# Clearing the sums on ScalarE, and reordering the starts of three gather-scatter sweeps of a graph network

### What does this kernel compute?

```python
deg = maximum(segment_sum(ones, dst), 1.0);  deg_isqrt = deg ** -0.5
x = layernorm(x + mean_over_edges(edge_attr_16, dst))                      # L0, "l0"
def rgcn(x, W, root, bias):                                                # L1, twice: "l1a", "l1b"
    out = x @ root + bias
    for r in range(8):
        mask = edge_type_8 == r
        s = segment_sum(x[src] * mask, dst);  cnt = segment_sum(mask, dst)
        out = out + (s / maximum(cnt, 1.0)) @ W[r]
    return out
x = layernorm(x + rgcn(relu(rgcn(x, W1, root1, b1)), W2, root2, b2))
x = layernorm(x + hyperbolic_layer(x, deg_isqrt, rel_weight[edge_type_230]))   # L2, "l2"
x = layernorm(x + message_layer(x, edge_attr_8))                           # L3
```

### Which lines change?

The clear of the sums moves from VectorE to ScalarE, as an activation that writes the absolute value of 0 times a constant: in "l1a" after the target one-hots of group 0, in "l1b" after those of group 1 and once the first node stage no longer needs the tile, in "l2" after those of group 0. VectorE makes the source one-hots of group 1 ahead of the rows of group 0. After "l0" TensorE forms the counts first and signals after each of the two; VectorE computes all that needs only the counts before it waits for the means. After "l1b" the two multiplications by the inverse counts go ahead of the index of the next gather.

```diff
+            def clear_sums(ph):
+                nc.scalar.activation(sums_flat, count[:, 0:1].to_broadcast([P, SUMS * FS]), ACT.Abs, scale=0.0
+                                     ).then_inc(s_evac[ph], 1)
+            def lanes_a(g, s, i):
+                lane_hots(0, "l1a", g, s)
+                if not not_first(g):
+                    clear_sums("l1a")
+            def lanes_b(g, s, i):
+                lane_hots(1, "l1b", g, s)
+                if isinstance(g, int) and g == 1:
+                    act.wait_ge(s_h, 2)
+                    clear_sums("l1b")
             act.wait_ge(s_table, 1)
-            pairs(act, lambda g, s, i: lane_hots(0, "l1a", g, s))
+            pairs(act, lanes_a)
             act.wait_ge(s_used["l1a"], NG)
             act.wait_ge(s_lanehot["l1a"], NG)
-            pairs(act, lambda g, s, i: lane_hots(1, "l1b", g, s))
+            pairs(act, lanes_b)
...
             lane_hots(2, "l2", 0, 0)
+            clear_sums("l2")
             ask_root(0)
...
                 lanes_hot(ph, 0, 0, 0)
-                V.memset(sums_flat, 0.0).then_inc(s_evac[ph], 1)
+                lanes_hot(ph, 1, 1, 0)
                 own_rows(ph, 0, 0)
-                lanes_hot(ph, 1, 1, 0)
                 pairs(dve, group, tail=2)
...
             link(V.reciprocal(s_["h"][:, :], s_["f"][:, :]))
-            link(V.tensor_tensor(na[:, :, :], misc[:, 0:NW * D].rearrange("p (w d) -> p w d", d=D), bc(s_["h"], D), ALU.mult))
-            link(V.tensor_tensor(nb[:, :, :], na[:, :, :], xin[:, :, :], ALU.add))
             link(V.reciprocal(s_["g"][:, :], s_["g"][:, :]))
             link(V.tensor_tensor(s_["f"][:, :], s_["g"][:, :], deg[:, :], ALU.mult))
             link(V.tensor_scalar(s_["f"][:, :], s_["f"][:, :], EPS, None, ALU.add))
             link(V.reciprocal(s_["f"][:, :], s_["f"][:, :]))
             link(V.tensor_tensor(w_node[:, :], s_["g"][:, :], s_["f"][:, :], ALU.mult))
+            link(V.tensor_scalar(inv_rel[:, :, :], counts, 1.0, None, ALU.max))
+            V.reciprocal(inv_rel[:, :, :], inv_rel[:, :, :]).then_inc(s_inv, 1)
+            taken()
+            link(V.tensor_tensor(na[:, :, :], misc[:, 0:NW * D].rearrange("p (w d) -> p w d", d=D), bc(s_["h"], D), ALU.mult))
+            link(V.tensor_tensor(nb[:, :, :], na[:, :, :], xin[:, :, :], ALU.add))
             layer_norm(nb[:, :, :])
             V.memset(tick[:, :], 0.0).then_inc(s_table, 1)
             split_features("l1a", xc)
-            link(V.tensor_scalar(inv_rel[:, :, :], counts, 1.0, None, ALU.max))
-            V.reciprocal(inv_rel[:, :, :], inv_rel[:, :, :]).then_inc(s_inv, 1)
...
             messages("l1b")
+            mean_of(0, H1)
+            mean_of(1, H1)
             V.scalar_tensor_tensor(gather_row[:, :], src_row[:, :], float(R2), rel230_f[:, :], ALU.mult, ALU.add
                                    ).then_inc(s_index, 1)
-            mean_of(0, H1)
-            mean_of(1, H1)
             split_relations()
...
-            for to, c0, c1 in ((misc[:, 0:NW * D], 0, D), (counts_ps, D, F0)):
+            for to, c0, c1 in ((counts_ps, D, F0), (misc[:, 0:NW * D], 0, D)):
                 for b in range(BW0):
                     last = M.matmul(to, select0[:, SHIFT0 - BN0 * b:SHIFT0 - BN0 * b + P],
                                     sums_0[:, b:NB0:BW0, c0:c1], start=(b == 0), stop=(b == BW0 - 1))
-            last.then_inc(s_posed, 1)
+                last.then_inc(s_posed, 1)
```

### What does the profiler show before the change?

How to read it: one execution, slowest core, us unless ns; L and a number is a source line. 1 busy time by engine, 2 the same in 40 slices (tenths; PEclk the granted TensorE clock), 3 DMA queues, 4 the chain that set the end, 5 groups by cost and what they waited for, 6 DMA issues and landing times.

```text
span 2950.3 us, 79296 instructions
## 1 busy us (share of the span) xinstructions
PE 2534.6 (86%) x26124; PEld 2146.8 (73%) x26125; DVE 2269.5 (77%) x5453; ACT 1832.7 (62%) x3966; POOL 1531.3 (52%) x1710
## 2 busy tenths in 40 slices
PE   0759999997899999997567889998885799999995
PEld 0649999995688888886227889888884566666662
DVE  8876666664777777773658898998994899999994
ACT  0026777772355555550246888888882799999990
POOL 0017777771666666660006777777771244444440
PEclk9979999998899999998898999999996899999998
DMA  4013211111211111110592111111212122222220
GB/s 164 0 26 81 52 36 36 38 34 40 48 48 45 46 37 33 31 31 13 224 412 50 34 36 37 37 37 37 35 31 89 64 93 92 92 93 93 92 75 4
DMA packets 126910, 191.45 MB, mean 65 GB/s; under 512 B 44660, under 2 KB 103500, under 8 KB 123128
## 3 DMA queue, kind: packets, MB, share of 16 engines
q1 hardware_dynamic: 85176, 176.32, 18.0%
q0 software_dynamic: 41664, 14.30, 4.4%
HBM read 141.04 MB, written 49.47 MB: 65 GB/s over the span
## 4 chain that ended last, share of the span: by engine, by line
DVE 35%; PE 26%; issue 17%; POOL 8%; DMA 7%; DVEq 4%; ACT 2%; ACTq 0%; SPq 0%; POOLq 0%
PE acc L1707 14%; POOL rows L689 8%; DVE edge_keys L1578 7%; PE acc L1687 7%; DVE big L1599 4%; DMA rows<-x_table,gather_row 4%; DVE rows L1136 3%; DMA t_table<-big 3%; DVE big L1617 2%; DVE big L1148 2%; DVE big L1101 1%; DVE moving L1187 1%; PE acc L1889 1%; PE acc L1865 1%; DVE big L1057 1%
## 5 line engine op out<-in xcount | busy, mean ns | idle before, releaser
L1707 PE MATMUL acc<-big 128*128 128x144 bf16 (+1 forms) x10044 | 890.1, 251 | 119.8 <-DVE big L1061 83.9
L1707 PEld LDWEIGHTS acc<-big 128*128 128x128 bf16 x10044 | 776.4, 101 | 213.1 <-issue 89.3
L751 ACT ACTIVATE node_work<-count,edge_keys 128x128 bf16<-128x128 f32 x2418 | 725.7, 387 | 35.4 <-PE acc L1687 15.6
L689 POOL DMA_INDIRECT rows<-t_table,gather_row x496 | 499.2, 1006 | 191.8 <-issue 134.3
L1687 PE MATMUL acc<-select,hot_lane 128*128 128x32 f32 (+2 forms) x4836 | 570.9, 277 | 23.3 <-DVE select L1270 22.9
L1687 PEld LDWEIGHTS acc<-select,hot_lane 128*128 128x128 f32 x4836 | 560.1, 193 | 30.2 <-issue 28.4
L757 ACT ACTIVATE hot_lane<-node_work 128x1664 f32<-128x1664 bf16 x186 | 296.0, 1592 | 423.4 <-PE acc L1687 421.2
L689 POOL DMA_INDIRECT rows<-h_table,src_node x434 | 411.6, 948 | 246.6 <-issue 115.0
L689 POOL DMA_INDIRECT rows<-x_table,gather_row x372 | 359.3, 966 | 270.6 <-DMA x_table<-xc 156.9
L1687 PE MATMUL acc<-big,edge_keys 128*128 128x400 bf16 x2418 | 430.6, 333 | 21.7 <-DVE edge_keys L1578 21.6
L1101 DVE TENSOR_TENSOR big<-acc,hot_window 128x432 f32<-128x432 f32 (+2 forms) x496 | 295.0, 603 | 170.0 <-PE acc L1707 159.2
(11 more groups left out here) (340 smaller groups left out, 3094.5 us busy)
## 6 DMA issues: line engine op xcount, KB each, us to landing
t_table<-big SPq DMA_DIRECT2D x25, 1840.0 KB, 6.5
hot_lane<-near_rows SPq DMA_DIRECT2D x62, 416.0 KB, 3.4
hot_lane<-window_rows SPq DMA_DIRECT2D x62, 416.0 KB, 3.5
big<-lane_rows SPq DMA_DIRECT2D x62, 224.0 KB, 3.2
big<-lane_rows SPq DMA_DIRECT2D x62, 192.0 KB, 3.1
big<-lane_rows SPq DMA_DIRECT2D x62, 160.0 KB
big<-rel_rows SPq DMA_DIRECT2D x62, 160.0 KB
rows<-t_table,gather_row POOLq DMA_INDIRECT x496
```

Of the source, the lines that this page charges most:

```text
L689: nc.gpsimd.indirect_dma_start(out=rows[:, s, k, 0:dim], out_offset=None, in_=table, in_offset=bass.IndirectOffsetOnAxis(ap=row[:, t:t + 1 ...
L751: last = nc.scalar.activation(lane_far[:, k * P:(k + 1) * P], count[:, 0:P], ACT.Abs, scale=-1.0, bias=dst_key[:, bass.ds(g * G + k, 1)])
L1707: last = M.matmul(to[:, k - k0, :], hot_T[ph][s][c][:, k * P:(k + 1) * P], x_part[ph][i][:, c * XW[ph]:(c + 1) * XW[ph]], start=(c == 0 an ...
```

### How fast was the old version?

| | before |
|---|---|
| median of 3 | 2951.82 us (2951.32 to 2952.32) |
| the profiled execution | 2952.11 us, span 2950.3 us |
| mean granted TensorE clock | 0.947 |
| TensorE matmul busy | 2534.6 us (86%) |
| VectorE busy | 2269.5 us (77%) |
| ScalarE busy | 1832.7 us (62%) |
| GpSimd busy | 1531.3 us (52%) |
| chain that ended last | DVE 35%, PE 26%, issue 17%, POOL 8%, DMA 7% |

### What was predicted before the run?

Serial work at three sweep starts and two node stages was taken to set the gain, later groups keeping their pace. Terms 3.5 + 3.3 + 1.0 + 3.8 = 11.6 us, 11.3 taken, gave 2940.5 us, range 2936.0 to 2945.5.

### What happened to the run time?

The edit hardly moved the run time (-0.34%).

The changed kernel takes 2941.24 us (median of 6, 2940.54 to 2941.72) against 2951.57 us of before in the same comparison. The ratio is 0.9966, 95% interval 0.9953 to 0.9978: faster by 10.3 us (6.5 to 13.9). Timed again on another occasion the change took 2941.63 us against 2952.01 us, ratio 0.9962 (0.9948 to 0.9975).

What follows compares the result with a forecast made beforehand.

Steps and rivals of the forecast that it cites:

- Second sweep, closed gap: Start of the second sweep, paced by TensorE: with the second one-hots ready, its idle gap of 3.3 us closes.
- the clock, and gathers that later groups wait for: Later groups, paced by gather landings and a differently granted TensorE clock, eat the head start: about 2960 us; slower 0.02.
- First layer to first sweep: Work on counts runs beside the means' matmuls, so x_table is stored 2.5 us earlier; gathers pacing the sweep carry that.
- The 0.95 us more, from a gather that waited for a product: First sweep: the 0.95 us a gather waited for the select product is also saved, making 3.5 us there.
- Behind the second sweep: Node stage after the second sweep: the gather index, 1.0 us, leaves the path of the mean.
- Third sweep: Start paced by VectorE: first own message could start 3.8 us earlier, and the gathers idle for it follow.
- ScalarE's clear: Clear of the sums on ScalarE: 6.4 us, from 1.59 us for 1664 elements, ending ahead of its first use.

### Why was the prediction right, and where its terms were off?

The forecast was 2940.5 us, from a sum of 11.6 us of which 11.3 were taken; measured were 2941.24 us and 10.3 us. Two parts of the change, about equal in the measured time, make the outcome.

The first, and the largest single stage, is the order of VectorE's work at the start of the second sweep: the source one-hots of group 1 (the rows of zeros and ones with which TensorE picks source rows out of a table on chip) now exist before TensorE has finished the products of group 0. That start, from the first product to the first window, shrank from 21.57 to 15.02 us. With this reordering alone, the clear left on VectorE, it took 15.70 us and the kernel 4.95 us less (ratio 0.9982, 0.9973 to 0.9991). With the clear on ScalarE alone it took 21.27 us, and the kernel showed no gain (ratio 1.0000, 0.9991 to 1.0009).

The second is the order of work in the two node stages, behind the first layer and behind the second sweep. With these two changed alone the kernel took 4.7 us less (ratio 0.9983, 0.9973 to 0.9992).

**Second sweep, closed gap: right mechanism, term too small.** The step said that the 3.3 us in which TensorE stood idle close. They did: the products of both groups became one run of 108 matmuls. But this term gave 6.55 us, twice its size. The products themselves went from 8.84 + 9.57 = 18.41 us to 15.18 us. In the trace of before the granted clock was 1.00 (2.4 GHz) ahead of the gap, fell in the gap and stood at 0.50 (1.2 GHz) for the first 4.7 us behind it; after the change it stayed at 1.00. With 16 matmuls of zeros put into the gap, with nothing else changed, the 54 products behind it took 6.79 us and not 9.57 us, and the start got 2.77 us shorter although work was added. The Trainium skill (TensorE: Matmul & The Clock Gate, What's actually happening) says that "the default state is throttled, and activity releases the throttle"; the trace agrees, 0.50 behind the idle stretch and 1.00 in the unbroken run. The prediction had named the clock, and gathers that later groups wait for, as what might eat the gain. The clock doubled it. The gathers of this sweep did change, to 1055 ns each from 948 ns, but from its first window to its last window add the sweep took 582.00 us (582.03 before).

**First layer to first sweep: 2.5 us forecast for the store of x_table, 2.57 us measured** (19.36 to 16.79 us). The reading was that VectorE idles 8.46 us behind 16 matmuls of which the counts need about a third. It now starts on the counts 3.06 us behind the first matmul and is done with them before the means are. **The 0.95 us more, from a gather that waited for a product, did not show.** The wait is gone from the trace, and the gather that had waited, the 19th, is issued 26.41 us behind the store of x_table and not 27.05 us. Yet from that store to the last gather's issue the sweep took 474.65 us (474.82 before): 0.17 us. Among the five traced kernels that clear on VectorE that span moved by 3.7 us, so a term of 1 us in it cannot be read from one trace.

**Behind the second sweep: 1.0 us forecast, 0.85 us measured** (8.26 to 7.41 us). The gather index, 0.99 us, now runs while TensorE mixes. With the stages behind the first layer and behind the second sweep changed alone, the kernel took 4.7 us less (2.4 to 8.0), where the two stages account for 3.5 us: the sweep that gathers pace hands an earlier start on, as the prediction had it.

**Third sweep: 3.8 us forecast, 3.38 us measured** (first one-hots to first message, 21.13 to 17.75 us). VectorE's first product of this sweep did come 8.3 us behind the first one-hots and not 12.0, a gain of 3.68 us; 0.3 us was lost before the message. Before the change VectorE set this stretch, so here the order by itself gave nothing (21.27 us) and the clear on ScalarE by itself 2.11 us (19.02 us). The last 1.3 us need both. The gain is less than the 6.94 us for which the clear kept VectorE (1.33 us idle in front of it and 5.61 us), as VectorE now waits 1.94 and 0.99 us for TensorE ahead of its first product.

**ScalarE's clear** was put at 6.4 us from a row of 1664 elements; it took 5.74 us. An estimate from the two rows, as if both followed one line, is 0.83 ns an element and 0.2 us fixed; by it the fixed part had been scaled too. It lies off the path in all three sweeps, so this cost the forecast nothing.

**The sum.** The four measured stages give 2.57 + 6.55 + 0.85 + 3.38 = 13.35 us, and the median moved by 10.3 us (6.5 to 13.9). So the total came out near the forecast partly by luck: a term that was 3.3 us too small met a gather's 0.95 us that did not show and a shortfall of 3 us between stages and median. The two traced executions, 2952.11 and 2940.64 us, show where part of that shortfall lies. In the trace of the change the copy of the first sums, ahead of everything that was changed, starts 1.45 us later (185.91 against 184.46 us; 184.99 to 186.27 in the other six kernels, none of which changes anything ahead of it). Another 0.4 us is spread over the stretches between the stages, and the remaining 1.1 us is the difference between one execution of each and the medians. The first two lie within what unchanged stretches differ by from trace to trace.

Whether the move of the clear costs something in the first sweep stays open. With the clear put back on VectorE and all else of the change kept, the kernel took 2943.66 us, only 2.0 us more than the change in the same comparison (2941.63 us), where the stages differ by 4.1 us. In the traces with the clear on ScalarE the first sweep's 372 gathers took 967 to 970 ns each, without it 958 to 966 ns. But between the traces of before and of the change that sweep lost nothing, and the intervals of the two kernels overlap.

### What carries over to other kernels?

When a stage starts, ask which operand the next engine lacks and make that one first, ahead of longer work that nobody waits for yet: a 5.6 us clear on VectorE cost 0.7 us in the second sweep once the one-hots stood ahead of it (15.70 against 15.02 us). Price an idle stretch of TensorE as its length plus the slow clock behind it, here 3.3 + 3.2 us, and look at the granted clock on both sides of the gap before summing. Where an engine is the limit itself, as VectorE was in the third sweep, order alone gave nothing; taking work away gave 2.1 us, and only then was the order worth another 1.3 us. Look also at the idle time in front of an instruction, as the 1.33 us in front of the clear belonged to its price.

### What did the runs show of the hardware?

A TensorE gap of 3.16 to 3.32 us, three kernels alike, was followed by 54 products in 9.57 to 9.73 us; with a gap of 1.41 us behind a filler they took 6.79 us, with one of 0.28 us 6.78 us. So adding matmuls that compute nothing shortened the stage by 2.77 us. A clear of 128 x 6656 float32 took 5.61 us as a memset on VectorE, with 1.33 us in front in which VectorE started nothing, 6.94 us together; as an activation on ScalarE it took 5.74 us, with no such gap in front.

The gathers of the second sweep took 946 to 948 ns each in the three kernels with the gap of TensorE at its start, and 1033 to 1057 ns in the five without it or with the filler in it, at the same pace of the sweep (581.7 to 582.1 us in all eight). From 1000 to 1022 us of the trace two of the gathers take 1.70 and 1.73 us after the change; before, none takes over 1.14 us, and GpSimd idles 1.13 and 1.14 us ahead of two of them. Why is open.
